# Moving the loads of the residual and of the next image's strips from SyncE's DMA queue to ScalarE's

**Trace summary.** The page is one execution under the profiler, slowest core; times in us unless marked ns, Lnnn a source line. Parts: engine busy times, 40 slices in busy tenths (PEclk is TensorE's granted clock), DMA queues, the critical chain, the costliest instruction groups (busy, mean ns, idle before and its releaser), DMA issues. The chain is left out here.

```text
span 3438.7 us, 65251 instructions
## 1 busy us (share of the span) xinstructions
PE 3200.7 (93%) x19496; PEld 2663.5 (77%) x19496; DVE 2737.0 (80%) x6951; ACT 1682.6 (49%) x3249; POOL 1804.5 (52%) x2312
## 2 busy tenths in 40 slices
PE   5798898988999999999899989899999999999999
PEld 3476676766788787887788878788888878888888
DVE  3488888879787888888888878788889989899643
ACT  3455555545554555554445444455545545455311
POOL 0266666656555555554455555555556656566100
PEclk9899999999999999999999999999999999999999
DMA  7899999999899999999899989899999989899301
GB/s 257 278 382 370 383 351 354 402 389 359 283 323 332 314 335 319 329 349 355 284 330 343 317 318 318 316 318 357 315 331 346 361 330 345 335 345 367 134 31 46
DMA packets 338806, 1087.80 MB, mean 316 GB/s; under 512 B 36816, under 2 KB 91632, under 8 KB 338192
## 3 DMA queue, kind: packets, MB, share of 16 engines
q0 software_dynamic: 259200, 943.83, 75.3%
q1 hardware_dynamic: 79248, 139.86, 11.3%
HBM read 1000.23 MB, written 83.33 MB: 315 GB/s over the span
## 5 line engine op out<-in xcount | busy, mean ns | idle before, releaser
L437 POOL DMA_INDIRECT corners<-table,entry x1800 | 1692.7, 940 | 1224.9 <-PE p_turn L624 763.4
L853 DVE SCALAR_TENSOR_TENSOR p_blend<-corners,weight,p_blend 128x256 f32<-128x256 f32 x3600 | 1492.5, 482 | 408.8 <-ACT p_blend L467 396.3
L639 PE MATMUL p_acc<-val,wdef 128*128 128x256 f32 x7200 | 1745.0, 387 | 16.2 <-DVE x L866 16.2
L639 PEld LDWEIGHTS p_acc<-val,wdef 128*128 128x128 f32 x7200 | 1330.0, 195 | 164.4 <-DVE x L866 17.2
L476 ACT ACTIVATE val<-p_turn 128x512 f32<-128x512 f32 x900 | 535.9, 595 | 1286.9 <-PE p_turn L624 1233.4
L467 ACT ACTIVATE p_blend<-corners,small,weight 128x256 f32<-128x256 f32 x1800 | 956.8, 563 | 184.6 <-DMA corners<-table,entry 151.5
L853 DVE SCALAR_TENSOR_TENSOR corners<-corners,weight,p_blend 128x256 f32<-128x256 f32 x1800 | 778.8, 474 | 0.0
L624 PE MATMUL p_turn<-idn,corners 128*128 128x128 f32 x3600 | 585.7, 282 | 145.1 <-DVE corners L853 109.3
L624 PEld LDWEIGHTS p_turn<-idn,corners 128*128 128x128 f32 x3600 | 432.0, 145 | 291.2 <-issue 112.8
L750 PE MATMUL p_moe<-xm,wexp 128*128 128x256 f32 x1800 | 469.6, 384 | 0.0
L750 PEld LDWEIGHTS p_moe<-xm,wexp 128*128 128x128 f32 x1800 | 334.7, 191 | 53.1 <-issue 12.8
(11 more groups left out here) (99 smaller groups left out, 1452.5 us busy)
## 6 DMA issues: line engine op xcount, KB each, us to landing
table<-turned SPq DMA_DIRECT2D x240, 224.0 KB
corners<-table,entry POOLq DMA_INDIRECT x1800, 6.1
xin<-x_in_dram SPq DMA_DIRECT2D x20, 1280.0 KB, 11.1
x<-x_in_dram SPq DMA_DIRECT2D x20, 1280.0 KB, 9.4
out_dram<-x SPq DMA_DIRECT2D x20, 1280.0 KB, 7.9
wdef<-w_deform_dram SPq DMA_DIRECT2D x1, 2304.0 KB, 9.7
table<-strip SPq DMA_DIRECT2D x8, 168.0 KB
wexp<-w_expert_dram SPq DMA_DIRECT2D x1, 1024.0 KB, 10.3
```

The costliest lines, as they stand in the source:

```text
L437: nc.gpsimd.indirect_dma_start(corners[:, local % RING, :], None, tables[step.sample][:, :], bass.IndirectOffsetOnAxis(ap=entry[j][:, t, k ...
L639: mm = nc.tensor.matmul(p_acc[j % 2][:, PIX * m:PIX * (m + 1)], wdef[:, HALVES * k + h, P * m:P * (m + 1)], val[:, l % 2, h, :], start=(k ...
L853: nc.vector.scalar_tensor_tensor(out=corners[:, unit, 0:CH] if c == 3 else acc, in0=corners[:, unit, CH * c:CH * (c + 1)], scalar=weight[j ...
```

**Timings so far.**

| what | value |
|---|---|
| median of three runs | 3436.0 us (3435.09 to 3439.94) |
| the profiled execution | 3440.49 us, span 3438.7 us |
| TensorE busy | 3200.7 us, 93% |
| VectorE busy | 2737.0 us, 80% |
| ScalarE busy | 1682.6 us, 49% |
| GpSimd busy | 1804.5 us, 52% |
| mean granted TensorE clock | 0.974 |
| store of a strip (`out_dram<-x`), issue to landing | 7.9 us median, 20 stores |
| load of a residual strip (`x<-x_in_dram`), issue to landing | 9.4 us median, 20 loads |
| load of an image strip (`xin<-x_in_dram`), issue to landing | 11.1 us median, 20 loads |

**Computes.**

```python
offsets = _offset_conv(gn(x), w_off)
x1 = x + _deform_conv(gn(x), offsets, w_deform)     # 4 gathers, blend, einsum('bckhw,ock->bohw')
t = gn(x1)                                          # tokens
gate = one_hot(argmax(t @ Wr))                      # top 1 of 4, weight 1
out = x1 + einsum('ne,end->nd', gate, t @ We) + t @ Ws
```

**Modification.** The residual load leaves SyncE's program and stands at the head of each strip in ScalarE's program, with its wait for the store. The loads of the next image's strips stand in ScalarE's program in slots 1, 3, 5, 7 and 9 of an image's last strip, each behind the `copy_val` of its slot. The loads of images 0 and 1, the table's stores and the stores of finished strips stay on SyncE.

```diff
             def strip_body(step, s, last):          # SyncE
-                if step.sample is not None:
-                    q = STRIPS * step.sample + s
-                    if step.expert is not None:
-                        sp.wait_ge(out_stored, 16 * START + (q - STRIPS) * 16)
-                    sp.dma_start(x1[:, bass.ds(q % STRIP_RING, 1), :, :, :]..., x[step.sample, ...]
-                                 ).then_inc(resid_in, 16)
                 if step.only_table:
 ...
-                elif last and step.sample is not None and step.refill is not None:
-                    sp.wait_ge(staged, STAGE * STRIPS * (step.table + 1))
-                    for i in range(STRIPS):
-                        sp.wait_ge(conv_done, START + PAIRS * (STRIPS * step.sample + s) + LOAD_SLOTS * i + 1)
-                        load_x(step.refill, i)
 ...
         def _(act):                                 # ScalarE
+            def load_residual(step, s):
+                q = STRIPS * step.sample + s
+                if step.expert is not None:
+                    act.wait_ge(out_stored, 16 * START + (q - STRIPS) * 16)
+                nc.scalar.dma_start(x1[:, bass.ds(q % STRIP_RING, 1), :, :, :]..., x[step.sample, ...]
+                                    ).then_inc(resid_in, 16)
+
+            def refill_x(step, s, i):
+                act.wait_ge(staged, STAGE * STRIPS * (step.table + 1))
+                act.wait_ge(conv_done, START + PAIRS * (STRIPS * step.sample + s) + LOAD_SLOTS * i + 1)
+                nc.scalar.dma_start(xin[:, :, 1 + PATCH * i:1 + PATCH * (i + 1), :]..., x[step.refill, ...]
+                                    ).then_inc(x_in[i], 16)
 ...
             def strip_body(i, step, s, last):
 ...
+                if step.sample is not None:
+                    load_residual(step, s)
                 for j in range(COLS):
                     for k in range(TAPS):
 ...
                                 copy_val(q, l + 1)
+                            if last and step.refill is not None and l % LOAD_SLOTS == 1 and l // LOAD_SLOTS < STRIPS:
+                                refill_x(step, s, l // LOAD_SLOTS)
```

More of the change, by code:

```diff
@@ L319, in load_x @@
             def load_x(image, i):
-                sp.dma_start(xin[:, :, 1 + PATCH * i:1 + PATCH * (i + 1), :].rearrange("p h r c -> p h (r c)"),
+                nc.sync.dma_start(xin[:, :, 1 + PATCH * i:1 + PATCH * (i + 1), :].rearrange("p h r c -> p h (r c)"),
                              x[image, :, :, STRIP_PIX * i:STRIP_PIX * (i + 1)].rearrange("h p n -> p h n")
@@ L347, in strip_body @@
             def strip_body(step, s, last):
-                if step.sample is not None:
-                    q = STRIPS * step.sample + s
-                    if step.expert is not None:
-                        sp.wait_ge(out_stored, 16 * START + (q - STRIPS) * 16)
-                    sp.dma_start(x1[:, bass.ds(q % STRIP_RING, 1), :, :, :].rearrange("p o h r c -> p (o h) (r c)"),
-                                 x[step.sample, :, :, bass.ds(STRIP_PIX * s, STRIP_PIX)].rearrange("h p n -> p h n")
-                                 ).then_inc(resid_in, 16)
                 if step.only_table:
@@ L455, in _ @@
             act.wait_ge(zeroed, ZEROED)
+            def load_residual(step, s):
+                q = STRIPS * step.sample + s
+                if step.expert is not None:
+                    act.wait_ge(out_stored, 16 * START + (q - STRIPS) * 16)
+                nc.scalar.dma_start(x1[:, bass.ds(q % STRIP_RING, 1), :, :, :].rearrange("p o h r c -> p (o h) (r c)"),
+                                    x[step.sample, :, :, bass.ds(STRIP_PIX * s, STRIP_PIX)].rearrange("h p n -> p h n")
+                                    ).then_inc(resid_in, 16)
+            def refill_x(step, s, i):
+                act.wait_ge(staged, STAGE * STRIPS * (step.table + 1))
+                act.wait_ge(conv_done, START + PAIRS * (STRIPS * step.sample + s) + LOAD_SLOTS * i + 1)
+                nc.scalar.dma_start(xin[:, :, 1 + PATCH * i:1 + PATCH * (i + 1), :].rearrange("p h r c -> p h (r c)"),
+                                    x[step.refill, :, :, STRIP_PIX * i:STRIP_PIX * (i + 1)].rearrange("h p n -> p h n")
+                                    ).then_inc(x_in[i], 16)
             def scale_corner(q, l):
```

**After the run.** The kernel now needs 3.1% more time.

The changed kernel takes 3546.11 us (median of five runs, 3541.48 to 3548.26); the kernel before took 3436.0 us beside it (five runs, 3431.7 to 3440.07). The ratio is 1.0311, with a 95% interval of 1.03 to 1.0323: slower by 110 us. The profiled execution's span is 3545.2 us against 3438.7 us, 106.5 us more.

What follows compares the result with a forecast made beforehand. TensorE was taken to bound the kernel inside a strip. Twelve starts at 9.3 us (112), plus 8 for two image starts, less 14 for earlier stores, sum to 106 us over 3436: 3542 us, range 3505 to 3578.

Steps and rivals of the forecast that it cites:

- That ScalarE would stand until the store lands, and TensorE behind it: Strip's head: ScalarE stands until about 2031.3 us, copies val by 2032.3; TensorE's next turn loses about 7.9 us.
- That the delay is not won back within the strip: Inside a strip TensorE was busy 47.74 of 50 us, so a delay at its start is hardly won back.
- 9.3 us a start for TensorE, less 1 us for a store that lands earlier: Twelve strip starts inside images: 12 x 9.3 = 112 us; stores landing earlier save 1 us each, 14 in all.
- the clock: At a strip's start, idle TensorE's clock falls again: first product 3.27 us against 1.89, another 1.4 us.
- 4 us at each of two image starts: Two waits at an image's start, partly covered by the group norm's chain: an estimated 4 us each, 8 together.
- The next image's loads cost only their issue: Loads of the next image's strips wait for nothing the copy ahead has not waited for; only their issue costs.
- That nothing is gained elsewhere: SyncE's earlier table stores were said to gain nothing; no size was given.

**Why the prediction was right, and which of its terms were not.**

The main cause of the 110 us is a wait that changed its engine. A residual strip may be loaded only when the finished strip in the same place of the ring has been stored, and that store starts only in the new strip's first slot. On SyncE the wait was free: it came to 117 us in 14 waits, and with the wait and its loads put back there, only the next image's loads staying on ScalarE, the kernel took 3441.75 us against 3439.75 for the kernel before. At the head of ScalarE's program of the strip it stands ahead of the copies that TensorE needs. With that wait alone put on ScalarE, and every load left on SyncE, the kernel took 3544.65 us against 3439.75; with all the moved loads left on ScalarE, but the residual's with its wait six slots later wherever a store is waited for, 3431.92 us.

- **That ScalarE would stand until the store lands, and TensorE behind it: right.** In the changed kernel's trace ScalarE stood for the store 12 times, and TensorE stood 117.9 us for its copies, where the trace before has 3.5 us of that wait. The Trainium skill says, in "PSUM — Partial Sum Buffer", section "Engine vs sequencer instructions", that ScalarE's queue is a strict FIFO; by that rule a wait ahead of a copy holds the copy, and the trace agrees (at one start of image 2 the copy came 0.64 us behind the load's issue, after 19.23 us of standing).
- **That the delay is not won back within the strip: right.** Inside a strip of the kernel before TensorE was busy 47.74 of 50 us, and after each strip's start the traces before and after, set side by side at the ends of the patches, run in step to 0.8 us, but for up to 1.4 us at the ends of some strips.
- **9.3 us a start for TensorE, less 1 us for a store that lands earlier: too small.** It came to 9.8 us a start, 118 us in all, where these terms made about 100. At that start of image 2, the wait made 8.0 us (first to second turn 12.02 us against 4.00) and the clock, which fell again to 1.2 GHz as forecast, 1.7 (from the second turn's start to the end of the product behind it 4.03 us against 2.33). The prediction had the clock at 1.4, without the turn itself (1.11 us against 0.60). The store was not what the sum lacked: at the twelve starts it landed after 7.0 us in the mean, against 9.1 before, more than the 1 us of the forecast. The forecast was worked out from one strip, and the strips differ (TensorE's wait for the copy was 5.3 to 11.3 us in the twelve); how the missing 1.5 us a start divides over them is not shown.
- **4 us at each of two image starts: wrong, it was nothing.** The traces differ by -0.2 and -0.5 us there. The store ran beside the group norm's chain, and ScalarE was ready before TensorE's turn was. The prediction knew of the overlap, but took half of the wait as left over, from no row.
- **The next image's loads cost only their issue: right.** With these ten loads alone on ScalarE the kernel took 3441.75 us, a ratio of 1.0003.
- **That nothing is gained elsewhere: wrong.** The prediction looked only at starts with a store, and at SyncE's table stores. In image 0, which waits for no store, SyncE had issued each residual load but the first some 35 us early, into a stretch where the DMA engines were full with gathers; from ScalarE it goes at the strip's start. In the patch with the first of these loads ScalarE then stood 3.6 us for gathers instead of 7.9. All of this gave about 10 us back (10.4 by the end of the first strip of image 1). With the load merely held to the strip's start in SyncE's own queue, the kernel before became 11 us faster (3428.64 us). In "DMA: Bandwidth & Descriptors", section "Issuing engines are not separate DMA queues", the Trainium skill says that DMAs of all issuing engines run on the same 16 DMA engines; by that rule the queue that issues the load should not matter, and the traces agree (by the end of the first strip of image 1, 11.5 us were gained with the held load in SyncE's queue, and 10.4 with it in ScalarE's).

So 3542 us against the measured 3546 is partly chance: the 18 us too little at the strip starts are cancelled by 7 too much at the image starts and 10 us of unforeseen gain. The prediction was right in the mechanism and the largest term.

**What to carry to other kernels.**

A DMA moves to another engine with its wait: what the new engine must stand for, and what stands behind that in its program, sets the price (9.0 us a start here), and the issue itself is small beside it (about 0.7 us a start here). On an engine that feeds TensorE, put such a load at a place of the program where its semaphore has long come, here some slots into the strip, with the reader still later. And where the DMA engines are full, a load that nobody needs yet is better held back: issued here in the fourth patch of the strip before, some 35 us early, it delayed gathers that were needed at once.

**What the runs showed of the hardware that was not expected.**

In images 1 to 3 a residual strip of 1280 KB loaded at the head of ScalarE's strip, where the DMA engines are less busy (a share of 0.65 in 20 us around one such start), landed in 5.8 us in the median; the same load six slots later, among running gathers, took 10.5 us, and in SyncE's queue before 8.7. The faster landing was worth nothing, since the strip's residual is first read in slot 12; the 2.5 to 4 us by which an early load of image 0 lengthened the patch that it ran in were on the path.
